# Attention rows of two blocks handled in one piece, with the gated product and the residual together in the odd steps

**Trace summary.** One profiled execution on the slowest core, in us unless ns is written; L12 is line 12 of the kernel. 1 busy time (PEld: TensorE's weight loads), 2 busy tenths in 40 slices (PEclk: granted clock), 3 DMA queues, 4 the chain that ended last, 5 costly groups with the idle time before them and its releaser, 6 DMA issues.

```text
span 429.2 us, 15367 instructions
## 1 busy us (share of the span) xinstructions
PE 397.1 (93%) x5438; PEld 318.4 (74%) x5503; DVE 330.3 (77%) x857; ACT 299.4 (70%) x626; POOL 303.2 (71%) x282
## 2 busy tenths in 40 slices
PE   5888999999979999999989898889999999999996
PEld 5566677777757787777757687778888888888873
DVE  6597666569895655655545698889999999999993
ACT  3633565655536667687645689779998989898993
POOL 5506988755647977677746688678888888888883
PEclk9899999999998999999989999999999999999999
DMA  9950222200001565637985256648484939383600
GB/s 205 213 83 0 73 66 84 59 23 2 0 1 47 148 190 157 192 111 222 206 264 171 63 124 123 106 108 158 99 162 94 165 83 173 85 174 79 133 12 20
DMA packets 57312, 48.08 MB, mean 112 GB/s; under 512 B 14400, under 2 KB 53696, under 8 KB 55744
## 3 DMA queue, kind: packets, MB, share of 16 engines
q1 hardware_dynamic: 57280, 47.68, 47.8%
HBM read 24.85 MB, written 22.81 MB: 111 GB/s over the span
## 4 chain that ended last, share of the span: by engine, by line
PE 76%; DVE 7%; issue 5%; POOL 4%; ACT 3%; DMA 2%; SPq 1%; POOLq 0%; ACTq 0%; DVEq 0%
PE bank L1094 11%; PE bank L1281 11%; PE bank L1095 11%; PE bank L1096 11%; PE bank L1267 9%; PE bank L1265 4%; PE bank L1299 3%; PE bank L1300 3%; PE bank L1201 3%; PE bank L1310 2%; PE bank L1274 2%; PE bank L1113 2%; DMA q_scr<-qk_part 1%; POOL h_lo L525 1%; PE bank L1305 1%
## 5 line engine op out<-in xcount | busy, mean ns | idle before, releaser
L525 POOL TENSOR_TENSOR h_lo<-hid,h_hi 128x512 fp32r<-128x512 f32 x72 | 93.4, 1299 | 72.7 <-ACT h_hi L678 53.2
L1010 DVE TRANSPOSE_TENSOR_REDUCE mx<-bank 128x16 f32<-128x512 f32 x128 | 84.1, 695 | 4.6 <-PE bank L1267 2.3
L561 POOL TENSOR_TENSOR work<-sil,work 128x512 f16<-128x512 f32 x64 | 72.9, 1161 | 18.5 <-ACT work L722 9.4
L561 POOL TENSOR_TENSOR work<-hid,work 128x512 f16<-128x512 f32 x64 | 72.9, 1161 | 17.9 <-ACT work L722 12.0
L966 DVE TENSOR_TENSOR sil<-sil,bank 128x512 f32<-128x512 f32 x64 | 43.9, 685 | 47.0 <-PE bank L1096 41.7
L673 ACT ACTIVATE sil<-bank 128x512 f32<-128x512 f32 x72 | 43.0, 598 | 47.7 <-PE bank L1096 47.1
L1281 PE MATMUL bank<-nm_f,head_row 128*128 128x32 bf16 x2048 | 60.9, 176 | 0.0
L1281 PEld LDWEIGHTS bank<-nm_f,head_row 128*128 128x128 bf16 x2048 | 55.9, 96 | 0.5
L678 ACT CAST h_hi<-hid 128x512 fp32r<-128x512 f32 x72 | 44.2, 613 | 9.7 <-DVE hid L969 8.2
L969 DVE TENSOR_TENSOR hid<-sil,bank 128x512 f32<-128x512 f32 x64 | 43.9, 686 | 4.0 <-PE bank L1201 1.8
L715 ACT ACTIVATE hid<-bank 128x512 f32<-128x512 f32 x64 | 34.7, 595 | 9.6 <-PE bank L1281 7.7
(11 more groups left out here) (219 smaller groups left out, 1022.9 us busy)
## 6 DMA issues: line engine op xcount, KB each, us to landing
v_win<-v_scr SPq DMA_DIRECT2D x16, 400.0 KB, 3.2
q_stack<-q_scr SPq DMA_DIRECT2D x16, 384.0 KB, 7.5
k_stack<-k_scr SPq DMA_DIRECT2D x8, 480.0 KB, 5.9
shared<-k_scr SPq DMA_DIRECT2D x8, 480.0 KB, 5.6
v_scr<-v_tok SPq DMA_DIRECT2D x8, 400.0 KB, 2.5
q_scr<-qk_part SPq DMA_DIRECT2D x16, 192.0 KB, 2.4
x_all<-in_L_attn_x SPq DMA_DIRECT2D x8, 256.0 KB, 3.5
q_scr<-qk_part SPq DMA_DIRECT2D x16, 128.0 KB, 2.3
```

The costliest lines, as they stand in the source:

```text
L525: nc.gpsimd.tensor_tensor(h_lo[h][:, :], hid[h][:, :], h_hi[h][:, :].bitcast(f32), ALU.subtract).then_inc(hlo_ok, 1)
L561: nc.gpsimd.tensor_tensor(p_lo[k], prob[k][:, :], p_hi[k], ALU.subtract).then_inc(plo_ok, 1)
L1010: nc.vector.tensor_reduce(mx[k % 2][:, h * 2 * POS:(h + 1) * 2 * POS], ps_s[(k * HALVES + h) % SBANKS][:, :].rearrange("p (n q) -> p n q", ...
```

**Timings so far.**

| | PE | VectorE | ScalarE | GpSimd |
|---|---|---|---|---|
| busy, whole span | 93% | 77% | 70% | 71% |
| busy us of 15, 355 to 370 us | 14.58 | 14.69 | 13.90 | 12.87 |

**Task.**

```python
xn = _layernorm(x, axis=-1)
q, k, v = (heads(xn @ W.T) for W in (Wq, Wk, Wv))
scores = einsum('bhsd,bhswd->bhsw', q, k_window) / hd ** 0.5   # the last 64 keys of each query
attn = softmax(where(valid, scores, -inf), axis=-1)
s = einsum('bhsw,bhswd->bhsd', attn, v_window).reshape(B, S, D) @ Wo.T
g = silu(moe_ffn(xn))              # 16 experts of width 64, top 4, plus a shared one
return x + s * g
```

**Modification.** Reciprocal and normalising product are made once for two blocks, over both value banks, where they were made once per block. The two transpositions of finished rows go into one bank, one behind the other in the odd steps, and ScalarE copies them out with two copies of 128 columns in place of four of 64. The output projection of a tile and the transposition back of the tile before it are both in the even steps of TensorE, and the residual of one tile and the gated product of the next both in the odd steps of VectorE. The first value bank waits for VectorE's reads, the second one for ScalarE's copies. The order of the heads in the value banks is plain after the change, so that the matmuls write two pieces of 25 columns each. The launch and the FFN stage stay as they are.

```diff
-        o_rec = [ps[:, HEADS * VC:HEADS * VC + HEADS] for ps in ps_pv]
+        o_rec = ps_pv[1][:, HEADS * VC:HEADS * VC + 2 * HEADS]
+        value_pair = value_banks[:, :].rearrange("p (n w) -> p n w", n=2)[:, :, 0:HEADS * VC].rearrange("p n (h c) -> p n h c", c=VC)
...
+        def tile_ahead(b, t):
+            return (b, t - 1) if t else (b - 1, TILES - 1)
...
-                if not (first and j < O_LAG - 1):
-                    o_copy(b, j - O_LAG + 1)
+                if (j - O_LAG + 1) % 2 == 1 and not (first and j < O_LAG - 1):
+                    rows_out(b, (j - O_LAG + 1) // 2)
...
+            def rows_out(b, t):
+
+                act.wait_ge(ot_ok, b * TILES + t + 1)
+                at = t % TILES * P
                 for h in range(2):
                     rows = slice(h * BLK, (h + 1) * BLK)
-                    last = nc.scalar.copy(o_t[rows, at:at + BLK], ps_pv[j % 2][rows, rows])
+                    last = nc.scalar.copy(o_t[rows, at:at + P].rearrange("p (n q) -> p n q", n=2),
+                                          ps_pv[1][rows, 0:2 * P].rearrange("p (n q) -> p n q", n=2)[:, :, rows])
                 last.then_inc(otc_ok, 1)
...
+            def denominators(q):
+                wait(dve, onorm_ok, q)
+                dve.wait_ge(pv_ok, 2 * HALVES * (q + 1))
+                nc.vector.reciprocal(o_rec.rearrange("p (n h) -> p n h", n=2), value_pair[:, :, :, VC - 1]).then_inc(orec_ok, 1)
...
+            def normalise(q):
+                dve.wait_ge(osum_ok, 2 * (q + 1))
+                dve.wait_ge(orec_ok, q + 1)
+                wait(dve, ot_ok, q)
+                nc.vector.tensor_tensor(o_norm.rearrange("p n (h d) -> p (n h) d", d=HD), o_sum.rearrange("p n h d -> p (n h) d"),
+                                        o_rec.unsqueeze(2).to_broadcast([P, 2 * HEADS, HD]),
                                         ALU.mult).then_inc(onorm_ok, 1)
...
                 if rows:
-                    denominator(m, p)
-                    value_sum(m, p)
+                    if p == 1:
+                        denominators(q)
+                    value_sum(m, p, q)
                 if not tail:
                     minus_max(j, k)
-                if rows:
-                    normalise(m, p)
-                if not (first and k < OUT_LAG) and not (tail and k >= OUT_LAG):
+                if rows and p == 1:
+                    normalise(q)
+                if k % 2 == 1 and not (first and k < OUT_LAG) and not (tail and k >= OUT_LAG):
                     out_b, t = b if k >= OUT_LAG else b - 1, (k - OUT_LAG) % BLOCKS // 2
-                    if k % 2 == 0:
-                        gated(out_b, t)
-                    else:
-                        residual(out_b, t)
+                    if not (first and t == 0):
+                        residual(*tile_ahead(out_b, t))
+                    gated(out_b, t)
...
-                wait(pe, otc_ok, m - 1)
+                if p == 0:
+                    wait(pe, osum_ok, m - 1)
+                    wait(pe, orec_ok, q)
+                else:
+                    wait(pe, otc_ok, q)
...
-                        dst = ps_pv[p][:, pos * VC:(pos + 2) * VC]
+                        dst = ps_pv[p][:, 0:HEADS * VC].rearrange("p (o a c) -> p a o c", o=2, c=VC)[:, pos // 2, :, :]
...
+            def rows_transpose(q):
+                pe.wait_ge(onorm_ok, q + 1)
+                for n in range(2):
+                    last = nc.tensor.transpose(ps_pv[1][:, n * P:(n + 1) * P], o_norm[:, n, :], ident[:, :])
+                last.then_inc(ot_ok, 1)
...
                     if k % 2 == 0:
                         project_out(out_b, t)
-                    else:
-                        tokens_back(out_b, t)
-                if has(O_LAG):
-                    rows_transpose(j - O_LAG, (k - O_LAG) % 2)
+                        if not (first and t == 0):
+                            tokens_back(*tile_ahead(out_b, t))
+                if (k - O_LAG) % 2 == 1 and has(O_LAG):
+                    rows_transpose(b * TILES + (k - O_LAG) // 2)
```

More of the change, by code:

```diff
@@ L174, in build @@
         y_out = work[:, 2 * SEQ:3 * SEQ].rearrange("p (t d) -> p t d", d=D)
-        o_sum = sb("o_sum", [P, HEADS, HD], f32)
-        o_norm = [sb(f"o_norm{p}", [P, D], f32) for p in range(2)]
-        bank = [ctx.enter_context(nc.psum_tensor(f"bank{n}", [P, SEQ], f32)) for n in range(8)]
+        o_sum = work[:, 3 * SEQ:3 * SEQ + 2 * D].rearrange("p (n h d) -> p n h d", n=2, d=HD)
+        o_norm = work[:, 3 * SEQ + 2 * D:4 * SEQ].rearrange("p (n e) -> p n e", n=2)
+        bank = [ctx.enter_context(nc.psum_tensor(f"bank{n}", [P, SEQ], f32)) for n in range(4)]
+        value_banks = ctx.enter_context(nc.psum_tensor("value_banks", [P, 2 * SEQ], f32))
+        bank += [value_banks[:, n * SEQ:(n + 1) * SEQ] for n in range(2)]
+        bank += [ctx.enter_context(nc.psum_tensor(f"bank{n}", [P, SEQ], f32)) for n in (6, 7)]
         ps_g, ps_u, ps_c, ps_y, ps_m = bank[0:2], bank[2:4], bank[4:6], bank[6], bank[7]
@@ L740, in _ @@
                 seq(b, False)
-            for j in range(BLOCKS - O_LAG + 1, BLOCKS):
-                o_copy(BATCH - 1, j)
+            for t in range((BLOCKS - O_LAG + 1) // 2, TILES):
+                rows_out(BATCH - 1, t)
         @block.vector
@@ L1023, in max_low, with value_sum @@
                                         nm[k % 2][0:HALF_ROWS, :], ALU.subtract).then_inc(nm_ok, 1)
-            def denominator(j, p):
-                wait(dve, onorm_ok, j)
-                dve.wait_ge(pv_ok, HALVES * (j + 1))
[L1028 to L1033, removed]
-                                        AX.X, ALU.add).then_inc(osum_ok, 1)
[L1036 to L1042, removed]
+            def denominators(q):
+                wait(dve, onorm_ok, q)
+                dve.wait_ge(pv_ok, 2 * HALVES * (q + 1))
+                nc.vector.reciprocal(o_rec.rearrange("p (n h) -> p n h", n=2), value_pair[:, :, :, VC - 1]).then_inc(orec_ok, 1)
+            def value_sum(j, p, q):
+                dve.wait_ge(pv_ok, HALVES * (j + 1))
+                wait(dve, onorm_ok, q)
+                nc.vector.tensor_reduce(o_sum[:, p, :, :], value_pair[:, p, :, 0:PARTS * HD].rearrange("p h (n d) -> p h d n", n=PARTS),
+                                        AX.X, ALU.add).then_inc(osum_ok, 1)
+            def normalise(q):
[4 more added lines that the diff above has]
+                                        o_rec.unsqueeze(2).to_broadcast([P, 2 * HEADS, HD]),
                                         ALU.mult).then_inc(onorm_ok, 1)
@@ L1063, in step @@
                         row_max(j, k, h)
+                q = b * TILES + (k - PV_LAG) // 2
                 if rows:
-                    denominator(m, p)
-                    value_sum(m, p)
+                    if p == 1:
+                        denominators(q)
+                    value_sum(m, p, q)
                 if not tail:
                     minus_max(j, k)
-                if rows:
-                    normalise(m, p)
-                if not (first and k < OUT_LAG) and not (tail and k >= OUT_LAG):
+                if rows and p == 1:
+                    normalise(q)
+                if k % 2 == 1 and not (first and k < OUT_LAG) and not (tail and k >= OUT_LAG):
                     out_b, t = b if k >= OUT_LAG else b - 1, (k - OUT_LAG) % BLOCKS // 2
-                    if k % 2 == 0:
-                        gated(out_b, t)
-                    else:
-                        residual(out_b, t)
+                    if not (first and t == 0):
+                        residual(*tile_ahead(out_b, t))
+                    gated(out_b, t)
                 if not tail:
@@ L1085, in _ @@
                 step(BATCH, k, tail=True)
+            residual(BATCH - 1, TILES - 1)
         @block.tensor
@@ L1283, in shift, with values @@
                     last.then_inc(shift_ok, 1)
-            def values(b, j, m):
+            def values(b, j, m, q):
                 u, p = j // UNIT_BLOCKS, j % 2
@@ L1295, in values @@
                         pos = h * POS + 2 * pr
-                        dst = ps_pv[p][:, pos * VC:(pos + 2) * VC]
-                        v = v_win[u][:, j % 2, j % UNIT_BLOCKS // 2, pos * VC:(pos + 2) * VC]
+                        dst = ps_pv[p][:, 0:HEADS * VC].rearrange("p (o a c) -> p a o c", o=2, c=VC)[:, pos // 2, :, :]
+                        v = v_win[u][:, j % 2, j % UNIT_BLOCKS // 2, pos * VC:(pos + 2) * VC].rearrange("p (o c) -> p o c", o=2)
                         cols = slice(pr * P, (pr + 1) * P)
@@ L1301, in values @@
                     last.then_inc(pv_ok, 1)
-            def rows_transpose(m, p):
-                pe.wait_ge(onorm_ok, m + 1)
-                nc.tensor.transpose(ps_pv[p][:, 0:P], o_norm[p][:, :], ident[:, :]).then_inc(ot_ok, 1)
+            def rows_transpose(q):
[3 more added lines that the diff above has]
+                last.then_inc(ot_ok, 1)
             def project_out(b, t):
```

(7 more changed lines are left out.)

**Effect.** Change in run time: +8.7%.

The kernel after takes 468.95 us (median of 6 runs, 465.66 to 471.4), the kernel before 431.15 us beside it: ratio 1.0872, 95% interval 1.0836 to 1.0908. It is 37.8 us slower. The profiled execution took 467.88 us, with a span of 466.2 us and a mean granted clock of 0.960 (before: 430.95 us, 429.2 us, 0.988).

The account below looks back on a forecast made before the run. Attention was taken as bound by a chain through TensorE, with no engine far from idle full. Gains of 1.5 us (VectorE) and 2.5 us (ScalarE's loop turn) less 0.2 us (tail) made 3.8 us: 428.2 us, range 424.0 to 431.8.

Parts of the forecast that it names:

- the chain that sets the end runs through TensorE: Attention stage: no engine far from idle limits the end, but TensorE's chain does, its shift matmuls 2.67 us apart.
- VectorE's saving of 9 to 10 us, and 1.5 us from it: Attention, VectorE: merged reciprocal and product save 9 to 10 us; most becomes waiting for ScalarE, leaving 1.5 us gain.
- its loop through ScalarE: Attention, behind the row-max wait: shift, two exponentials, scores and values to the next shift, 2.69 us, nearly a period.
- ScalarE's loop turn, 2.5 us: End of each loop body: no copies in the last block, so ScalarE turns 0.42 us sooner, seven times, 2.5 us.
- The way to the other side: Attention: late paired copies delay odd-block values 0.15 us per pair, ScalarE's even block outlasts the step; 436 us, slower 0.08.

Follow-up runs that it names:

- the pairs alone: The kernel after with rows of two blocks still in one piece, but the kernel before's tile order: 431.99 us against 430.59 us, ratio 1.0027.

**Why the prediction was wrong.**

The forecast was 428.2 us, 3.8 us faster than before, with a range up to 431.8 us; the kernel took 468.95 us.

**The main cause.** SyncE issues the transfers of the attention in the order of its list. The store of a sequence's tile 0 stands there ahead of the load of the next sequence's second keys and queries, and it waits for VectorE's residual. The change moved that residual two steps back, into the next loop body. The store then goes out 6.2 us after the start of the body instead of 0.7 us, and the load, which needs nothing from the store, goes out behind it. It had 1.7 us to spare. So TensorE waits seven times, 28.6 us in all, and runs behind each wait at a granted clock of 0.50 to 0.60 for 3.4 us, about 1 us more each time. Five loop bodies take 137.1 us (first scores at 287.7 and at 424.8 us), or 27.4 us each, instead of 22.0 us: 4.1 us of waiting on average, 1.0 us at the lower clock, and 0.3 us that the paired rows cost (with the pairs alone a body took 22.3 us). Seven times 5.4 us come near the 37.8 us, but the loss is not even: the body ahead of these five loses 1.8 us, as it was slow before the change too, and the last one with what follows it 6.9 us. With the load put ahead of the store the changed kernel took 428.23 us; with nothing but the store held back the old kernel took 468.1 us.

The Trainium skill says in "DMA: Bandwidth & Descriptors", section "Anatomy of one DMA — SWDGE (gpsimd) path", that a semaphore wait happens on the issuing sequencer ahead of dispatch, while the DMA engines only work through their queues. That section follows a transfer that GpSimd issues; here SyncE issues them. The traces agree: store, keys and queries go out 0.6 us and 0.5 us apart as soon as the store's wait is over, before and after.

**The step that failed: "the chain that sets the end runs through TensorE".** That was so before; in the kernel after, the load of the queries lies on this chain seven times. The sum weighed only what VectorE, ScalarE and TensorE gain or lose. It left out that the moved residual releases a store, and that a load is queued behind this store. The diff had it in the line that makes the tile before the current one the one whose residual is taken. The range had no room for it, and the chance of 0.08 for slower stood for another way.

**VectorE's saving of 9 to 10 us, and 1.5 us from it.** It was sized from mean durations, one reciprocal of 233 ns and one product of 265 ns per pair of blocks. The durations did shrink about so: with the load ahead, one reciprocal of 334 ns stands for two of 233 ns and one product of 402 ns for two of 265 ns, 0.26 us a pair. But successive instructions overlap in the records, so the means are not what VectorE gets back. Its timeline with the load ahead:

```profile
333.90 0.33 DVE L1034 RECIPROCAL value_banks<-value_banks 128x32 f32<-128x32 f32 x1
334.15 0.49 DVE L1039 TENSOR_REDUCE work<-value_banks 128x128 f32<-128x384 f32 x1
...
334.75 0.40 DVE L1046 TENSOR_TENSOR work<-work,value_banks 128x256 f32<-128x256 f32 x1
335.18 0.25 DVE L1028 TENSOR_TENSOR nm_f<-nm_f 32x32 bf16<-32x32 f32 x1
```

From its start to the start of the next instruction, the reciprocal takes 0.25 us and the product 0.43 us here. Before, it was 0.14 us and 0.20 us, each twice a pair: 0.68 us both times, in the means of three bodies. With the pairs alone it was 0.57 us. VectorE's busy time over three bodies did not fall at all: it was 63.85 of 66.0 us before, 64.97 of 66.9 us with the load ahead and 64.83 of 66.9 us with the pairs alone. VectorE fills nearly the whole of a body in all three, so it may have a share in the 0.3 us that a body grew; that was not tried. The 1.5 us did not come either. TensorE's waits for the row maxima went from 2.4 to 1.8 us in three bodies, but a pair of steps took 5.51 us where it took 5.41 us. The prediction's own count left no room for that gain: its loop through ScalarE, 2.69 us, was already longer than the step of 2.67 us.

**ScalarE's loop turn, 2.5 us.** It did not come either. From the shift ahead of the turn to the next it took 3.10 us before and 349.90 - 346.85 = 3.05 us with the load ahead. The exponentials there began 0.67 us after the start of the shift in both kernels, as in any step. They were not late behind ScalarE's turn, so copies taken out ahead of that turn could not bring them forward. The profile names the second of them for TensorE's wait, but the first half of the scores waits in the kernel's text for the first one only. That one had ended at 349.62 + 0.60 = 350.22 us when TensorE loaded the next weights at 350.73 us, and at 287.70 us in the changed kernel TensorE went on 0.06 us before the second one's end. From the weights of the row maxima's transposition to the next weights it takes 0.61 us at this turn (350.12 to 350.73 us) and 0.16 us within a body (361.34 to 361.50 us). So the time seems to be TensorE's own turn of the loop; what it does in it is not shown.

**The way to the other side.** Named was a slip of the values behind the paired copies, 0.15 us a pair, with 0.2 us in the sum and 436 us as its outcome; 32 times 0.2 us on 431.96 us are 438.4 us. With the load ahead a slip of 0.13 us is there, but as the traces read it goes through GpSimd: the longer copies delay ScalarE's casts, these the low halves, and these the values. With it the body is 0.3 us longer, about 2 us in all. This path was not tried on its own. The paired rows alone, with the old order of the tiles, took 431.99 us, ratio 1.0027 (1.0003 to 1.0051).

That the changed kernel with the load ahead takes 428.23 us, the forecast to the first decimal, is no support for it. The old kernel with the load ahead took 426.47 us, so that time comes from the order of the loads, and in part from a higher granted clock ahead of the attention, and not from either named gain.

**What to carry to other kernels.**

When an operation moves to a later step, look up every semaphore that it raises, and every queue that waits for it: a store that waits holds back each load that stands behind it in the list of the issuing engine, needed or not. Reckon the slack of such a load as its first use less its issue and its transfer (here 361.73 - 352.52 - 7.5 = 1.7 us) and compare it with the shift in steps (two of 2.7 us). Put loads that are free to go ahead of stores that nobody waits for soon. And size what a merged instruction saves from start to next start in the timeline, and not by mean durations that overlap (here 0.68 us a pair before and 0.57 to 0.68 us after, where the means promised 0.26 us less).

**What was not expected.**

The old kernel itself gained by the order of the list: with the load ahead of the store it took 426.47 us, ratio 0.99 (0.9866 to 0.9935). Its steady bodies stayed at 22.0 us; the second body took 22.9 us instead of 25.8 us in the profiles. A further 1.7 us of the difference between these two profiles lie ahead of the attention, where the granted clock was higher and the edit moves no transfer. In the old kernel TensorE waited there for nothing that the profile shows:

```profile
PE bank L1274 <- issue: 2.3, 1, 2.3
PE bank L1299 <- issue: 1.1, 1, 1.1
```

With the load ahead, the longest such waits are these:

```profile
PE bank L1281 <- issue: 0.4, 1, 0.4
PE bank L1299 <- issue: 0.3, 1, 0.3
```

It is the first pass through the loop's instructions, and the load of the second keys goes out 1.8 us ahead of the body's start instead of 1.2 us behind it. What TensorE waits for there stays open.
